# Separate banks for the weight folds, cleared buffers, table loads and 2 KB weight pieces in a two-layer audio tower

## The diff under test

- First stage: the folds get four PSUM banks of their own (the ones that the loop uses later) and stand earlier in the prologue's order. The stores of zeros to xe, acc and out are issued here, from a part of the weight buffer that is set to zero once, in batches of the loop; the routing's small constants are loaded here too.
- Second stage: the statistics of the layer normalisation run six batches ahead with buffers for all batches, and the power on GpSimd is taken for groups of 1, 3, 4, 4 and 4 batches where it was one per batch; the loops over batches are written out. In the tile phase the scatter's row numbers are computed two tiles ahead.
- Third stage: TensorE does the next batch's G product after the past batch's logits; ScalarE does silu ahead of the copy and of exp.
- ScalarE's function tables are loaded by instructions written by hand, in all four stages.
- Fourth stage: each expert's gate and up weights are loaded with two neighbouring input rows to a partition, so pieces of 2 KB where they were 1 KB; the transposes of x then read every second column.

```diff
-PROLOGUE = [("basis", 0), ("freq", 0), ("tok", 0), ("zz", 0), ("freq", 1), ("tok", 1), ("zz", 1),
-            ("fold", 0), ("fold", 1), ("q", 0), ("fold", 2), ("k", 0), ("q", 1), ("v", 0), ("k", 1), ("fold", 3),
-            ("v", 1), ("fold", 4), ("q", 2), ("fold", 5), ("k", 2), ("q", 3), ("v", 2), ("k", 3), ("v", 3)]
+PROLOGUE = [("basis", 0), ("freq", 0), ("tok", 0), ("fold", 0), ("fold", 1), ("zz", 0), ("freq", 1), ("fold", 2),
+            ("tok", 1), ("q", 0), ("k", 0), ("fold", 3), ("zz", 1), ("q", 1), ("v", 0), ("k", 1), ("fold", 4),
+            ("v", 1), ("fold", 5), ("q", 2), ("k", 2), ("q", 3), ("v", 2), ("k", 3), ("v", 3)]
+FILLED_FIRST = [u for u in PROLOGUE if u[0] != "fold"]
...
+        fold_banks = [PT[:, 0, :], PT[:, 1, :], O[:, :], P[:, :]]
...
                 sp.dma_start(dst, src).then_inc(loaded, 16)
             sp.dma_start(xin[:, :, :], x_of(0)).then_inc(x_in, 16)
             for n, src in enumerate(chunks):
-                if n == SLOTS:
-                    for b in range(2):
-                        bank, k = Start().gen(("freq", b))
-                        sp.wait_ge(emptied[bank], k)
-                        sp.dma_start(xin[:, :, :], x_of(b + 1)).then_inc(x_in, 16)
+                if n in (SLOTS, SLOTS + 2):
+                    b = 0 if n == SLOTS else 1
+                    bank, k = Start().gen(("freq", b))
+                    sp.wait_ge(emptied[bank], k)
+                    sp.dma_start(xin[:, :, :], x_of(b + 1)).then_inc(x_in, 16)
                 if n >= SLOTS:
-                    bank, k = Start().gen(("fold", n - SLOTS))
-                    sp.wait_ge(filled[bank], k)
+                    sp.wait_ge(fold_full, n - SLOTS + 1)
                 dst = wraw[:, n % SLOTS, :].rearrange("p (c n) -> p c n", c=DC if n < len(FOLDS) else 4)
                 sp.dma_start(dst, src).then_inc(w_in[n % SLOTS], 16)
...
+            def clear_xe(n):
+                sp.dma_start(xe[bass.ds(n * (128 * ZROWS), 128 * ZROWS), :].rearrange("(p a) d -> p (a d)", a=ZROWS),
+                             zeros[:, 0:ZROWS * ROW]).then_inc(g.cleared, 16)
+
+            def clear_acc(n):
+                sp.dma_start(acc[bass.ds(n * 512, 512), :].rearrange("(p a) d -> p (a d)", a=4),
+                             zeros[:, 0:4 * D]).then_inc(g.cleared, 16)
...
+            sp.dma_start(g.tcst[:, :], w["tile_consts"]).then_inc(g.gate_in, 16)
+            sp.dma_start(g.bgate[:, :], w["L0_ffn_bg"].rearrange("(a e) -> a e", a=1).broadcast_to([HT, E0])).then_inc(g.gate_in, 16)
             body(Step(0, 1))
+            sp.wait_ge(zeros_set, 1)
             with sp.Fori(1, B // 2 - 2) as i:
                 body(Step(i, 0))
+                clear_xe(3 * i - 3)
+                clear_xe(3 * i - 2)
                 body(Step(i, 1))
+                clear_xe(3 * i - 1)
+                clear_acc(i - 1)
...
+            done = B // 2 - 3
+            for n in range(3 * done, FILLS):
+                clear_xe(n)
+            for n in range(done, ACCROWS // 512):
+                clear_acc(n)
+            for t in range(CAP1 // 128):
+                sp.dma_start(out[OUTROWS - 128 * (t + 1):OUTROWS - 128 * t, :], zeros[:, 0:D]).then_inc(g.cleared, 16)
+            sp.wait_ge(g.cleared, 16 * (FILLS + ACCROWS // 512 + CAP1 // 128))
...
 
-                g, done = fill(s, name)
                 n = name[1]
+                g, done = fold_banks[n % 4], fold_full
+                wait_for(pe, fold_done, n - 3)
                 pe.wait_ge(w_in[n % SLOTS], 16 * (n // SLOTS) + 16)
                 for c in range(DC):
-                    mm = pe.matmul(g[:, :], basis[:, c, :], wraw[:, n % SLOTS, CHUNK * c:CHUNK * c + CHUNK],
+                    mm = pe.matmul(g, basis[:, c, :], wraw[:, n % SLOTS, CHUNK * c:CHUNK * c + CHUNK],
                                    start=(c == 0), stop=(c == DC - 1))
                 mm.then_inc(done, 1)
...
+            act.preload_act_table_set("exp_and_others")
...
 
             st = Start()
             dve.memset(freq[KF:KF + 1, :], 1.0).then_inc(ones_set, 1)
...
-            sp.dma_start(wgate[:, :, :], w["L0_ffn_Wg"].rearrange("(c p) e -> p c e", p=128)).then_inc(gate_in, 16)
-            sp.dma_start(tcst[:, :], w["tile_consts"]).then_inc(gate_in, 16)
-            sp.dma_start(bgate[:, :], w["L0_ffn_bg"].rearrange("(a e) -> a e", a=1).broadcast_to([HT, E0])).then_inc(gate_in, 16)
...
-            sp.wait_ge(zeroed, 2)
-            for n in range(FILLS):
-                rows = 128 * ZROWS
-                sp.dma_start(xe[bass.ds(n * rows, rows), :].rearrange("(p a) d -> p (a d)", a=ZROWS),
-                             zero[:, :]).then_inc(cleared, 16)
-            for n in range(ACCROWS // 512):
-                sp.dma_start(acc[512 * n:512 * n + 512, :].rearrange("(p a) d -> p (a d)", a=4),
-                             zero[:, 0:4 * D]).then_inc(cleared, 16)
-            for t in range(CAP1 // 128):
-                sp.dma_start(out[OUTROWS - 128 * (t + 1):OUTROWS - 128 * t, :], zero[:, 0:D]).then_inc(cleared, 16)
...
 
             def statistics(b):
-                if not (isinstance(b, int) and b == 0):
-                    dve.wait_ge(ln_done, b)
                 for it in range(2):
-                    dve.bn_stats(stats[:, it, :], h[:, bass.ds(b * (2 * D) + D * it, D)]).then_inc(ln_stat, 1)
+                    dve.bn_stats(stats[:, 2 * b + it, :], h[:, bass.ds(b * (2 * D) + D * it, D)]).then_inc(ln_stat, 1)
                 settle(ln_stat, 2 * b + 2)
                 for it in range(2):
-                    dve.bn_aggr(mv[:, it, :], stats[:, it, :]).then_inc(ln_mv, 1)
-                dve.wait_ge(ln_mv, 2 * b + 2)
-                dve.tensor_scalar(rstd[:, :], mv[:, :, 1], EPS, None, ALU.add).then_inc(ln_eps, 1)
-
-            def norm(b, slot, i):
-                if i is not None:
-                    dve.wait_ge(scattered[slot], 32 * i)
+                    dve.bn_aggr(mv[:, 2 * b + it, :], stats[:, 2 * b + it, :]).then_inc(ln_mv, 1)
+                for first, end in POWERS:
+                    if b == end - 1:
+                        dve.wait_ge(ln_mv, 2 * end)
+                        dve.tensor_scalar(rstd[:, 2 * first:2 * end], mv[:, 2 * first:2 * end, 1], EPS, None,
+                                          ALU.add).then_inc(ln_eps, 1)
+
+            def norm(b):
+                slot = b % SLOTS
+                wait_for(dve, scattered[slot], 32 * (b // SLOTS))
                 dve.tensor_scalar(xn[:, slot, :, D], xn[:, slot, :, D], float(SLOTS * N), None, ALU.add)
-                dve.wait_ge(ln_pow, b + 1)
+                dve.wait_ge(ln_pow, 1 + [first <= b < end for first, end in POWERS].index(True))
                 for it in range(2):
-                    e = dve.tensor_scalar(xn[:, slot, it, 0:D], h[:, bass.ds(b * (2 * D) + D * it, D)], mv[:, it, 0:1],
-                                          rstd[:, it:it + 1], ALU.subtract, ALU.mult)
+                    n = 2 * b + it
+                    e = dve.tensor_scalar(xn[:, slot, it, 0:D], h[:, D * n:D * n + D], mv[:, n, 0:1],
+                                          rstd[:, n:n + 1], ALU.subtract, ALU.mult)
                 e.then_inc(ln_done, 1)
 
...
-            statistics(0)
-            norm(0, 0, None)
-            statistics(1)
-            for b in range(SLOTS):
-                norm(b + 1, (b + 1) % SLOTS, 1 if b == SLOTS - 1 else None)
+            for b in range(POWERS[1][1]):
+                statistics(b)
+            norm(0)
+            for b in range(POWERS[1][1], AHEAD):
+                statistics(b)
+            for b in range(B):
+                if b + 1 < B:
+                    norm(b + 1)
                 choose(b)
-                statistics(b + 2)
-                place(b, b)
-            with dve.Fori(1, B // SLOTS - 1) as i:
-                for q in range(SLOTS):
-                    b = SLOTS * i + q
-                    norm(b + 1, (q + 1) % SLOTS, i + (q == SLOTS - 1))
-                    choose(b)
-                    statistics(b + 2)
-                    place(b, q)
-            for q in range(SLOTS):
-                b = B - SLOTS + q
-                if q < SLOTS - 1:
-                    norm(b + 1, q + 1, B // SLOTS - 1)
-                choose(b)
-                if b + 2 < B:
-                    statistics(b + 2)
-                place(b, q)
-
+                if b + AHEAD < B:
+                    statistics(b + AHEAD)
+                place(b, b % SLOTS)
...
-            def power(b):
-                pool.wait_ge(ln_eps, b + 1)
-                pool.tensor_tensor(rstd[:, :], rstd[:, :], g.mhalf[:, :], ALU.pow).then_inc(ln_pow, 1)
+            def power(m):
+                at = slice(2 * POWERS[m][0], 2 * POWERS[m][1])
+                pool.wait_ge(ln_eps, m + 1)
+                pool.tensor_tensor(rstd[:, at], rstd[:, at], g.mhalf[:, 0:1].broadcast_to([HT, at.stop - at.start]),
+                                   ALU.pow).then_inc(ln_pow, 1)
...
```

(147 more changed lines are left out.)

47 lines of the change are left out of this document (24 added, 23 removed).

## What the kernel has to compute

```python
# x: (16, 512, 250); tokens n = 250 per batch, width 256, all float32
h = alpha * (dct(x^T)[:, :, :64] @ W + b)                 # token projection
h = h + causal_attention(layernorm(h))                    # 16 heads of 64, rotary, w_q, w_kv, w_out
h = h + top1_ffn(layernorm(h))                            # 8 experts, 256 -> 256 (gelu) -> 256
h = h + decay_attention(layernorm(h))                     # no softmax, weights exp(log(sigmoid(x Wd + bd)) * distance)
h = h + top4_ffn(layernorm(h)) + shared_ffn(layernorm(h)) # 32 experts, capacity 256, 256 -> 2x128 (silu * up) -> 256
```

## Where the time went without the edit

| what | value |
|---|---|
| time, median of 3 runs | 1360.7 us |
| profiled execution's own time | 1363.73 us |
| its span in the trace | 1361.9 us |
| mean granted TensorE clock | 0.90 of full speed |
| PE, PEld, DVE, ACT, POOL busy | 1048.3, 823.3, 800.3, 662.4, 899.4 us |
| DMA queue q1 (issued by SyncE) | 58956 packets, 82.23 MB, 19.2% of 16 engines' span |
| DMA queue q0 (GpSimd's scatters) | 31568 packets, 25.51 MB, 9.5% |
| d_x load, d_wgu load, d_wdn load, of each of 32 experts | 265 KB, 256 KB, 128 KB |
| zeros to xe, to acc, to out | 16 x 530 KB, 9 x 512 KB, 2 x 128 KB |

### One profiled run, no edit

The page is one execution under the profiler, slowest core; times in us unless marked ns, Lnnn a source line. Parts: engine busy times, 40 slices in busy tenths (PEclk is TensorE's granted clock), DMA queues, the critical chain, the costliest instruction groups (busy, mean ns, idle before and its releaser), DMA issues. The chain is left out here.

```text
span 1361.9 us, 25636 instructions
## 1 busy us (share of the span) xinstructions
PE 1048.3 (77%) x6866; PEld 823.3 (60%) x6867; DVE 800.3 (59%) x3572; ACT 662.4 (49%) x1855; POOL 899.4 (66%) x937
## 2 busy tenths in 40 slices
PE   5589999999999999998465577767777875288850
PEld 3267777777777777776354455556666664276630
DVE  1577777777777777764567233336787866133422
ACT  2167677777777777776010233226556663122210
POOL 0399889899998998993366133403667777567870
PEclk9799999999999999999555799979999998599985
DMA  3200000000000000000895222211333211289979
GB/s 119 75 17 16 16 16 16 15 15 15 15 15 15 15 8 8 0 2 1 246 300 170 80 82 80 67 57 49 98 95 90 69 24 27 70 201 236 233 139 371
DMA packets 90583, 108.43 MB, mean 80 GB/s; under 512 B 25680, under 2 KB 76424, under 8 KB 90396
## 3 DMA queue, kind: packets, MB, share of 16 engines
q1 hardware_dynamic: 58956, 82.23, 19.2%
q0 software_dynamic: 31568, 25.51, 9.5%
HBM read 59.21 MB, written 57.58 MB: 86 GB/s over the span
## 5 line engine op out<-in xcount | busy, mean ns | idle before, releaser
L476 ACT ACTIVATE pr<-sm,nmax 125x125 f32<-125x125 f32 (+1 forms) x512 | 224.7, 444 | 3.9 <-DVE nmax L620 3.8
L716 POOL TENSOR_TENSOR pr<-pr,rinv 125x250 f32<-125x250 f32 (+1 forms) x256 | 203.3, 816 | 16.7 <-DVE rinv L627 16.7
L704 POOL TENSOR_TENSOR rot<-rot,cst 128x500 f32<-128x500 f32 x128 | 150.7, 1177 | 71.0 <-DVE rot L638 69.5
L1732 POOL DMA_INDIRECT xe<-c_xr,c_rowi x128 | 156.6, 1223 | 44.5 <-issue 43.2
L620 DVE CUSTOM_DVE_ANT_0 sm<-Sp,cst 125x125 f32<-125x125 f32 (+1 forms) x512 | 150.0, 349 | 46.5 <-issue 46.5
L483 ACT COPY prT<-PT 125x750 f32<-125x750 f32 x128 | 100.8, 787 | 128.7 <-PE PT L344 128.7
L344 PEld LDWEIGHTS PT<-cst,pr 125*125 125x125 f32 x768 | 93.3, 188 | 52.3 <-issue 50.8
L344 PE MATMUL PT<-cst,pr 125*125 125x125 f32 x768 | 116.6, 288 | 9.9 <-POOL pr L716 9.6
L335 PE MATMUL Sp<-kT,qT 64*125 64x125 f32 (+1 forms) x1024 | 117.0, 347 | 0.2 <-DVE nmax L620 0.2
L373 PE MATMUL Pj<-wo,oT 128*125 128x256 f32 x768 | 102.8, 283 | 1.4 <-DVE oT L605 1.4
L373 PEld LDWEIGHTS Pj<-wo,oT 128*125 128x125 f32 x768 | 99.0, 188 | 5.7 <-DVE oT L605 1.6
(11 more groups left out here) (268 smaller groups left out, 2515.6 us busy)
## 6 DMA issues: line engine op xcount, KB each, us to landing
xe<-b_zero SPq DMA_DIRECT2D x16, 530.0 KB, 9.3
d_x<-xe SPq DMA_DIRECT2D x32, 265.0 KB, 4.3
d_wgu<-in_L_ffn_w_gate_up_dram SPq DMA_DIRECT2D x32, 256.0 KB, 3.9
xin<-in_x_dram SPq DMA_DIRECT2D x16, 500.0 KB, 3.5
b_xg<-xs SPq DMA_DIRECT2D x39, 128.5 KB, 2.1
acc<-b_zero SPq DMA_DIRECT2D x9, 512.0 KB, 11.1
b_w<-in_L_ffn_W_dram SPq DMA_DIRECT2D x16, 256.0 KB, 6.4
d_wdn<-in_L_ffn_w_down_dram SPq DMA_DIRECT2D x32, 128.0 KB, 4.5
```

The lines of the kernel that those rows point to most:

```text
L476: e = act.activation(pr[:, t % 2, hd, c], sm[:, t % 2, hd, c], ACT.Exp, bias=nmax[:, t % 2, it, hd:hd + 1], scale=-1.0, accum_out=sums[:, ...
L704: pool.tensor_tensor(turned, turned, cst[:, C_SIN:C_SIN + N].unsqueeze(1).broadcast_to([128, 2, N]), ALU.mult).then_inc(rot_set, 1)
L716: e = pool.tensor_tensor(part, part, rinv[:, t % 2, :, it:it + 1].broadcast_to([HT, 2, HT * (it + 1)]), ALU.mult)
L1732: pool.indirect_dma_start(xe[:, :], bass.IndirectOffsetOnAxis(ap=rowi[:, par, it, c:c + 1], axis=0), xr[:, par, it, :], None, bounds_check ...
```

## On the chip

Change in run time: -5.8%.

The changed kernel takes 1283.16 us (median of 4, 1279.58 to 1285.89) against 1360.88 us: a ratio of 0.9422, 95% interval 0.9394 to 0.945, so 5.8% faster. The span of the profiled execution went from 1361.9 to 1280.7 us, by 81.2 us.

| stretch, from the traces | before us | after us | difference |
|---|---|---|---|
| start to the first exp of the first stage | 75.9 | 59.0 | -16.9 |
| from there to the last softmax scaling | 565.5 | 567.4 | +1.9 |
| to the first row scatter to xs | 26.8 | 22.3 | -4.5 |
| routing: first to last scatter to xs | 80.5 | 65.4 | -15.1 |
| to the first scatter to ys | 21.5 | 20.5 | -1.0 |

A forecast was written before the change was run, and what follows sets the result against it. The prediction took the kernel as a row of stages with different limits and summed over them: 8 + 18 + 8 + 18 + 6 = 58 us off 1361 us, about 1303 us, with a range of 1278 to 1335 us.

The forecast's parts named there:

- Prologue: First 75 us: TensorE works 44.2 us, otherwise mostly waiting between folds sharing two banks; four own banks give about 8 us.
- Routing: 650 to 749 us: moving the zeros removes VectorE's 16.7 us scatter wait; fewer powers and earlier constants about 4; 18 us together.
- Tile phase: Second stage's tiles: 11.7 us of TensorE's row-load waits come from late row numbers; two tiles ahead they shrink by 8 us.
- Third stage: VectorE waits 38.2 us for silu; GpSimd, free only in 28.4 us, caps the gain; 18 us taken.
- Fourth stage: DMA engines 94% busy over 136 us; halving the gate and up weights' pieces saves perhaps a fifth of their share, 6 us.
- The way to the other side: Strided reads and third-stage table loads cost 3 us in each of 16 steps, DMA gains vanish: near 1368 us; slower: 0.03.

## Looking back

### Why the prediction was right, and which of its terms were not

The main cause of the 5.8% is not one thing but waits that were taken away in four places; the largest is the tile phase of the second stage, 26.1 of the span's 81.2 us. With the row numbers computed in the tile's own step again, and nothing else changed, the tile phase went from 87.4 back to 115.0 us and the kernel to 1313.16 us, a ratio of 0.9609 where the changed kernel has 0.9422.

The forecast was 1303 us with a range of 1278 to 1335; 1283.16 us lies inside, 20 us below the middle. In the order of the kernel:

- **Prologue: TensorE mostly waits between folds that share two banks, and own banks give 8 us. Measured 16.9 us up to the first exp.** The step had only the banks in it, and "mostly" was too much: of the 31 us in which TensorE's matmuls stood still, the folds waited 7.5 us for VectorE to empty a bank and other products 7.3 us for the folded weights; the token projection and the normalisation held them up for 7.8 and 6.1 us. With own banks in the old order (and the prologue's smaller changes, the place of the x loads and the table load) the first exp started at 66.0 us, 75.9 before, 9.9 us, and the folds' matmuls waited for no other engine, so that part was sized about right. The 7 us behind it are the new order, which puts the first folds at 14.4 us where they started at 28.7 us; that they fill time in which TensorE waited for the normalisation is read from the traces. That part was in the diff and in no term. In the new order two own banks do as well as four: the first exp came at 59.1 and 59.0 us.
- **Routing: the wait for scatters goes with the zeros, and 4 us come from fewer powers and earlier constants, 18 us in all. Measured 15.1 us in the routing and 4.5 us ahead of it.** Right in size and mostly in mechanism. With the zeros back the routing took 80.7 us (80.5 before, 65.4 in the changed kernel), the scatters took 8.5 us from issue to landing (3.9 in the changed kernel), and VectorE again waited 21.2 us for them. The grouped powers did not shorten it there. The attention loop, into which the zeros moved, took 567.4 us with them and without. Ahead of the first scatter 3.7 of the 4.5 us stayed with the zeros back; whether they come from the powers, the statistics or the earlier constants was not tried.
- **Tile phase: waits for row loads beyond the first are 11.7 us, of which 8 go. Measured 26.1 us.** This is the term that missed most, by its size; its cause was right, since row numbers computed in the tile's own step alone took the stretch back to 115.0 us. The 11.7 us came from one row, TensorE's matmuls into one of the two transpose banks. The other bank had 5.6 us; and TensorE's weight loads, a row of their own, waited 14.3 and 7.9 us for the same row loads, 22.2 us together. That sum comes near the 26.1 us; the other 4 were not taken apart. The time per tile fell from 113.5 / 38 = 2.99 us to 87.4 / 38 = 2.30 us, with 81.2 of 88 us now busy on TensorE.
- **Third stage: GpSimd caps the gain at 28.4 us; 18 us taken. Measured 9.6 us in the stage's start and 7.5 us in its steady part.** The sum is right, 17.1 us, the place half, and so the sum is in part luck. The prediction spoke only of the steady part; more than half of the gain came before the first scatter to xe, where GpSimd has little to do. Of the stage's table loads (1.28 us each, 64 before and 33 after) eight stood in that start before and three after, about 6 us less. With four loads a step and silu behind exp again the start took 58.2 us, as before (57.9); the loads and silu's place were undone together, so neither is shown to be the cause alone. In the steady part GpSimd was busy or in issue gaps 213.5 of 239 us before and 213.6 of 231 us after, so that work was a floor, as forecast. But the gain stopped short of it: VectorE's wait for silu fell by 29 us, while TensorE's weight loads for the next transposes waited 42.3 us for the normalised rows from VectorE, 22.2 before. The Trainium skill, in "ScalarE activation tables: per-element evaluation and per-set limits", section "What a function is on this engine", says that two functions in different sets are one load of 1283 ns apart and two in one set need no switch; the trace agrees: 1283 ns per load, and none between exp and ln now that both are taken from one set.
- **TensorE's later G product (the next batch's, now behind the past batch's logits)** stood in no term, and gains nothing: with the early one in its place the steady part took 225.1 us, with the late one 226.1 to 229.5 us. With ScalarE's old order and its four loads it goes with a loss: 258.7 us against 236.7 us before. These two kernels differ there in TensorE's order and in the exact place of the loads, and in the granted clock, 0.78 against 0.89, at which TensorE was busy 191 us with the matmuls that took 169 us before. Whether the late product or the clock comes first is not shown.
- **Fourth stage: the DMA engines are 94% busy, so halving the packets of the gate and up weights saves a fifth of their share, 6 us. Measured 1.1 us, within noise.** A step that failed. (A fifth of 28% of 136 us would have been 7.6 us.) Putting 1 KB pieces and plain transposes back gave 1283.57 us and a stage of 123.6 us (124.8 with 2 KB pieces, 123.8 to 127.3 in the other runs). The fifth had no source, and it is not there: per MB moved, the queue of the loads kept the DMA engines busy 2.57% of a 130 us stretch with 2 KB pieces and 2.63% with 1 KB pieces. That is 2% less; a fifth off the gate and up weights, 256 of its 649 KB per expert, would be 8%. The forecast also took the busy share for the limit, and that stays open. GpSimd's 64 scatters at 1.55 us with their gaps nearly fill the stage: in the 139 us from 1105 to 1244 us it was busy 101.2 us and in its own issue gaps 18.3 us, another 13.2 us it waited for the first expert's result, and only some 6 us in all for anything else. The chain that ended last runs elsewhere: a load of rows, 4.2 us to landing, and 3.4 us of TensorE, which frees the slot of the next load, two experts in 7.9 us. Both have the stage's pace, 3.9 us per expert. Neither faster scatters nor a load started earlier was tried.
- **The way to the other side: strided reads and table loads on the chain cost more than they give, near 1368 us.** It did not come. (Its terms, 48 us and the DMA gains of some 20 us on top of 1303, would give 1371.) The strided reads lengthened the transposes' weight loads from 141 to 208 ns and their matmuls from 273 to 283 ns; a round of four went from 0.66 to 0.74 us, on the chain of the row loads, too little to show in the stage's time. The Trainium skill's page "SBUF — State Buffer" says in its note on "SBUF cachelines" (section "Door 1: The DMA port swizzle") that a line has 16 bytes, that two hits in it are needed for full bandwidth, and that fp32 may be strided for free within the line's four elements. Every second fp32 column still hits each line twice, so by that rule the reads would have cost nothing; the weight loads, which read x here, took 208 ns against 141, and the measurement decides.

The terms missed in opposite directions: the prologue by 9 and the tile phase by 18 us too little, the fourth stage by 5 us too much. The total came out 20 us too high, and inside the range because the range was 57 us wide; it was right in the direction and in most of the causes, not in the sizes.

### What to carry to other kernels

When loads into a ring of buffers are released by a small operation, put that operation as far ahead as its inputs allow, and size the gain by the wait of the weight loads over all banks (here 22.2 us for a gain of 26.1), not by one row of the matmuls (11.7). A DMA share above 90% does not say what larger pieces will give: measure the engines' time per MB with both sizes (here 2% apart on the loads' queue), and look for every chain with the stage's pace before changing one. Bulk stores that nobody waits for belong in a stage whose queues idle: the small scatters beside them landed in 8.2 to 8.5 us, and in 3.9 us without them.

### What the runs showed of the hardware

- Reading every second fp32 column as the stationary operand of a transpose took 208 ns per weight load of 128x128 where neighbouring columns took 141 ns; the matmuls behind went from 273 to 283 ns.
- One power on GpSimd over 125x8 took 1.67 us where one over 125x2 took 0.72 us: grouping four saved 1.2 us of 2.9 us of its time, and none of the routing's while the zeros were stored there.
- The gate and up weights loaded in pieces of 2 KB where they were 1 KB: 17047 packets and 52.1% of 130 us for 20.24 MB on the loads' queue, against 20128 packets and 51.1% for 19.43 MB, so 2% less DMA time per MB on this queue, of whose bytes the gate and up weights are 39%.
- The scatters of rows to xs took 8.2 us to landing (median) beside 13 MB of zeros, 3.9 us without them and 8.5 us with them back.
- The scatters that add into DRAM occupied GpSimd 1.55 us each, those of plain rows to xe 1.23 us and to ys 1.0 us.
- The clock granted to TensorE in the routing was 0.50 before and after, 0.50 with the zeros back as well: half of full speed, the lower of its two levels, so 1.2 of 2.4 GHz, in a stage in which TensorE was busy 48 of 82 us before and 50 of 69 us after. In the steady part of the third stage it was 0.89 before (TensorE busy 169 of 239 us), 0.86 in the changed kernel (172 of 231 us) and 0.78 with silu behind exp and four table loads a step (191 of 260 us). The kernel before had four loads a step as well, so the loads alone do not explain 0.78; the cause is open.
